# A masked 3x3 convolution taken image by image in F32R high and low parts, with the second pair's norm between the first pair's batches

### What is the reference?

```python
def _L2_conv_ref(x, weight, bias):          # x: layer norm over channels of the residual stream
    TILE, THRESHOLD = 32, 1e-06
    def _tile_mask(x):
        N, C, H, W = x.shape
        xb = jnp.abs(x).reshape(N, C, H // TILE, TILE, W // TILE, TILE)
        active = xb.max(axis=(1, 3, 5)) > THRESHOLD
        m = jnp.repeat(jnp.repeat(active, TILE, axis=1), TILE, axis=2)
        return m[:, None, :, :].astype(x.dtype)
    x_sp = x * _tile_mask(x)
    y = jax.lax.conv_general_dilated(x_sp, weight, window_strides=(1, 1), padding=((1, 1), (1, 1)),
                                     dimension_numbers=('NCHW', 'OIHW', 'NCHW'))
    return y + bias[None, :, None, None]

x = x + _L2_conv_ref(_ln_c(x), L2_conv_weight, L2_conv_bias)
```

### What does the change do?

Each image gets planes of its own, in F32R, with the high part of its values (rounded to F32R by ScalarE) in partitions 0 to 63 and the rest (low part, VectorE) in 64 to 127. The weight has its high part in columns 0 to 63 and its low part in 64 to 127, both repeated for the two halves of the rows. One F32R matmul per tap and image then makes both halves of the output, which are turned back side by side and added by VectorE in two steps. The copy of the new X and the squares for the next norm move from VectorE to ScalarE. The planes' margins alone are set to zero. Norm statistics, mask and units are made for the first pair ahead of the convolution; those of the second pair come between the first pair's batches (a batch is 512 tokens' worth of both images), its scaling on GpSimd. The helpers of `layer_norm` are split into functions for one group, with the same order for the other stages.

```diff
+        planes = sb("c_planes", [P, B, Q, PADH, PADH], FR)
+        blocks, weight = sb("c_blocks", [P, K3, P], F32), sb("c_weight", [P, K3, P], FR)
+        back = ctx.enter_context(nc.psum_tensor("c_back", [P, 2, 2, BANK], F32))
+        small = turned[:, 1, 0:3 * P].rearrange("p (n k) -> p n k", k=P)
...
         @block.gpsimd
         def _(pool):
             ln.gpsimd_centre(pool)
-            pool.memset(planes[:], 0.0).then_inc(planes_zero, 1)
+            for b in range(B):
+                for margin in (planes[:, b, :, 0:PADH:PADH - 1, :], planes[:, b, :, 1:1 + HH, 0:PADH:PADH - 1]):
+                    pool.memset(margin.bitcast(F32), 0.0).then_inc(margins_set, 1)
+            pool.wait_ge(masked, 2)
+            for g in range(ln.GROUPS // 2, ln.GROUPS):
+                ln.scale_group(pool, g)
...
+            def low(u):
                 for i in range(2):
+                    dve.wait_ge(high_ready, 2 * u + i + 1)
+                    dve.tensor_tensor(unit_planes(half_rows(1), u, i), unit_turned(u, i),
+                                      unit_planes(half_rows(0), u, i).bitcast(F32), ALU.subtract).then_inc(low_ready, 1)
+
+            def halves(b):
+                dve.wait_ge(back_ready, 2 * b + 2)
+                if b >= 2:
+                    dve.wait_ge(x_stored, b - 1)
+                got = back[:, b % 2].rearrange("p i (g h c) -> p g i h c", g=4, h=2)
+                dve.tensor_tensor(sum_x[b % 2][:], batch_of(tiles, b), got[:, :, :, 0], ALU.add).then_inc(half_added, 1)
+                dve.wait_ge(half_added, b + 1)
+                dve.tensor_tensor(sum_x[b % 2][:], sum_x[b % 2][:], got[:, :, :, 1], ALU.add).then_inc(x_ready, 1)
+
+            def centre(b):
+                dve.wait_ge(x_ready, b + 1)
+                dve.tensor_reduce(total[:], sum_x[b % 2][:], AX_X, ALU.add).then_inc(total_ready, 1)
+                dve.wait_ge(total_ready, b + 1)
+                dve.tensor_scalar(mean[:], total[:], 1.0 / C, None, ALU.mult).then_inc(mean_ready, 1)
+                dve.wait_ge(mean_ready, b + 1)
+                dve.tensor_tensor(batch_of(next_tiles, b), sum_x[b % 2][:], spread(mean), ALU.subtract).then_inc(centred_ready, 1)
+
+            def variance(b):
+                dve.wait_ge(squares_ready, b + 1)
+                if b:
+                    dve.wait_ge(var_set, b)
+                dve.tensor_reduce(square_sum[:], squares[b % 2][:], AX_X, ALU.add).then_inc(square_sum_ready, 1)
+                dve.wait_ge(square_sum_ready, b + 1)
+                dve.tensor_tensor(chunk_tiles(variances, *part_of(b)), square_sum[:], share[:], ALU.mult).then_inc(var_set, 1)
+
+            for g in range(4):
+                ln.sum_group(dve, g)
+            dve.memset(share[:], 1.0 / C).then_inc(share_set, 1)
+            ln.variance(dve, 0)
+            ln.variance(dve, 1)
+            largest_of(0, 0)
+            ln.variance(dve, 2)
+            ln.variance(dve, 3)
+            ln.add_eps(dve, 0)
+            largest_of(0, 1)
+            ln.sum_group(dve, 4)
...
+            ln.invert(dve, 0)
+            largest_scaled(0)
+            ln.sum_group(dve, 5)
+            take_by_tile(0)
+            ln.sum_group(dve, 6)
+            make_mask(0)
+            ln.sum_group(dve, 7)
+            apply_mask(0)
             dve.wait_ge(masked, 1)
+            for g in range(4):
+                ln.scale_group(dve, g)
+                if g:
+                    low(2 * g - 2)
+                    low(2 * g - 1)
+            low(6)
+            low(7)
+            for g in range(4, 8):
+                ln.variance(dve, g)
+            ln.add_eps(dve, 1)
+            for b in range(BATCHES):
+                for u in units_in(b):
+                    low(u)
+                if b == 3:
+                    apply_mask(1)
+                halves(b)
+                centre(b)
+                if b:
+                    variance(b - 1)
+                if b == 0:
+                    largest_of(1, 0)
+                    largest_of(1, 1)
+                    ln.invert(dve, 1)
+                    largest_scaled(1)
+                if b == 1:
+                    take_by_tile(1)
+                if b == 2:
+                    make_mask(1)
+            variance(BATCHES - 1)
...
         @block.scalar
         def _(act):
+            def high(u):
+                act.wait_ge(turned_ready, u + 1)
+                for i in range(2):
+                    act.activation(unit_planes(half_rows(0), u, i), unit_turned(u, i), ACT.Copy).then_inc(high_ready, 1)
...
+            act.wait_ge(margins_set, 2 * B)
+            for u in range(BANDS):
+                high(u)
+            ln.deviations(act, 1)
+            act.wait_ge(bias_set, 1)
+            for b in range(BATCHES):
+                y_out(2 * b)
+                for u in units_in(b):
+                    high(u)
+                y_out(2 * b + 1)
+                if b:
+                    store_x(b - 1)
+                    square(b - 1)
+            store_x(BATCHES - 1)
+            square(BATCHES - 1)
...
         @block.tensor
         def _(pe):
...
+            def convolve(n):
+                s, q, r = part_of(n // 2)
+                if n >= 2:
+                    pe.wait_ge(y_ch_ready, n - 1)
+                for t in range(K3):
+                    y, x = q // 2 + t // 3 - 1, q % 2 + t % 3 - 1
+                    window = planes[:, 2 * s + n % 2, y % 2 * 2 + x % 2, 1 + y // 2 + 16 * r:17 + y // 2 + 16 * r,
+                                    1 + x // 2:1 + x // 2 + HH]
+                    mm = pe.matmul(conv[:, n % 2, :], weight[:, t, :], window, start=(t == 0), stop=(t == K3 - 1))
+                mm.then_inc(conv_ready, 1)
+
+            def turn_back(n):
+                b = n // 2
+                pe.wait_ge(y_ch_ready, n + 1)
+                if b >= 2:
+                    pe.wait_ge(x_ready, b - 1)
                 for g in range(4):
+                    mm = pe.transpose(back[:, b % 2, n % 2, g * P:(g + 1) * P], y_ch[:, n % 2, g * P:(g + 1) * P], k.ident[:])
                 mm.then_inc(back_ready, 1)
 
+            turn_largest(0)
+            turn_by_tile(0)
+            spread_mask(0)
+            for u in range(BANDS):
+                turn_unit(u)
+            pe.wait_ge(weight_low_set, 2)
+            pe.wait_ge(margins_set, 2 * B)
+            pe.wait_ge(low_ready, 2 * BANDS)
+            for b in range(BATCHES):
+                if b == BATCHES // 2:
+                    pe.wait_ge(low_ready, 2 * UNITS)
+                convolve(2 * b)
+                if b:
+                    turn_back(2 * b - 1)
+                for u in units_in(b):
+                    turn_unit(u)
+                convolve(2 * b + 1)
+                turn_back(2 * b)
+                if b == 1:
+                    turn_largest(1)
+                if b == 2:
+                    turn_by_tile(1)
+                if b == 3:
+                    spread_mask(1)
+            turn_back(2 * BATCHES - 1)
```

More of the change, by code:

```diff
@@ L112, in half_of, with average @@
         return buf[:, h * HALF * GT:(h + 1) * HALF * GT]
-    def scalar_squares(act, evacuate=None):
[L116 to L122, removed]
+    def average(act, g):
+        act.wait_ge(total_ready, g + 1)
+        act.activation(stat(mean, g), stat(total, g), ACT.Copy, scale=1.0 / C).then_inc(mean_ready, 1)
@@ L124, in scalar_squares, with square, deviations @@
+    def square(act, g):
+        act.wait_ge(centred_ready, g + 1)
+        act.activation(cols(n.normed, g), cols(n.centred, g), ACT.Square).then_inc(squares_ready, 1)
+    def deviations(act, h):
+        act.wait_ge(vare_ready, h + 1)
+        act.activation(half_of(std, h), half_of(vare, h), ACT.Sqrt).then_inc(std_ready, 1)
+    def scalar_squares(act, evacuate=None):
         for g in range(2):
-            average(g)
+            average(act, g)
         for g in range(GROUPS):
             if g + 2 < GROUPS:
-                average(g + 2)
@@ L129, in scalar_squares @@
-            act.wait_ge(centred_ready, g + 1)
-            act.activation(cols(n.normed, g), cols(n.centred, g), ACT.Square).then_inc(squares_ready, 1)
+                average(act, g + 2)
+            square(act, g)
             if g == HALF + 1:
-                deviations(0)
+                deviations(act, 0)
         if evacuate:
             evacuate(0)
-        deviations(1)
+        deviations(act, 1)
         if evacuate:
             evacuate(1)
-    def vector_rstd(dve, scale=None):
[L141 to L163, removed]
@@ new lines, in vector_rstd, with scale_group @@
+    def vector_rstd(dve, scale=None):
+        for g in range(HALF):
+            variance(dve, g)
+        add_eps(dve, 0)
+        for g in range(HALF, HALF + 2):
+            variance(dve, g)
+        invert(dve, 0)
+        if scale:
+            scale(0)
+        for g in range(HALF + 2, GROUPS):
+            variance(dve, g)
+        add_eps(dve, 1)
+        invert(dve, 1)
+        if scale:
+            scale(1)
```

(113 more changed lines are left out.)

85 lines of the change are left out of this document (41 added, 44 removed).

### Where does the old version spend its time?

One profiled execution on the slowest core, in us unless ns is written; L12 is line 12 of the kernel. 1 busy time (PEld: TensorE's weight loads), 2 busy tenths in 40 slices (PEclk: granted clock), 3 DMA queues, 4 the chain that ended last, 5 costly groups with the idle time before them and its releaser, 6 DMA issues. The chain is left out here.

```text
span 3655.6 us, 44875 instructions
## 1 busy us (share of the span) xinstructions
PE 3032.2 (83%) x16295; PEld 1936.5 (53%) x16295; DVE 2248.1 (61%) x3429; ACT 1174.7 (32%) x1717; POOL 1375.5 (38%) x1292
## 2 busy tenths in 40 slices
PE   5688888888888888877954985699999999999986
PEld 3376777777777777754633443244444444444444
DVE  4656666666666666658856455666666666666643
ACT  4011111111111111125532113555555455554443
POOL 2377777777777777729932001000000000000000
PEclk7888888887878787879986997699999999999998
DMA  4653333333333333310020011000000000000012
GB/s 122 141 142 105 105 104 104 104 105 104 104 105 105 104 104 105 105 47 0 0 54 7 0 32 26 0 1 1 1 1 1 1 1 1 1 1 1 1 22 79
DMA packets 147442, 195.99 MB, mean 54 GB/s; under 512 B 93540, under 2 KB 106822, under 8 KB 146823
## 3 DMA queue, kind: packets, MB, share of 16 engines
q0 software_dynamic: 55296, 151.07, 14.4%
q1 hardware_dynamic: 92039, 43.43, 5.1%
HBM read 172.90 MB, written 21.50 MB: 53 GB/s over the span
## 5 line engine op out<-in xcount | busy, mean ns | idle before, releaser
L711 POOL DMA_INDIRECT g_corners<-corner_table,g_index x1152 | 1096.8, 952 | 439.4 <-issue 350.6
L877 PE MATMUL g_turned<-ident,g_weighted 128*128 128x128 f32 (+1 forms) x5120 | 805.9, 330 | 156.8 <-DVE g_weighted L728 156.7
L877 PEld LDWEIGHTS g_turned<-ident,g_weighted 128*128 128x128 f32 (+1 forms) x5120 | 772.9, 233 | 224.9 <-DVE g_weighted L728 186.5
L1936 DVE TENSOR_REDUCE a_piece_max<-a_pieces 128x1 f32<-128x1024 f32 x492 | 601.9, 1223 | 359.1 <-PE a_pieces L1755 356.6
L1904 ACT ACTIVATE a_probs<-a_scores 128x1024 f32<-128x1024 f32 x512 | 503.2, 1020 | 581.1 <-PE a_scores L1831 580.6
L728 DVE TENSOR_TENSOR g_weighted<-g_corners,g_weight_now 128x2304 f32<-128x2304 f32 x128 | 327.0, 2555 | 306.9 <-DMA g_corners<-corner_table,g_index 297.7
L1787 PE MATMUL a_outs<-a_probs,a_value 128*64 128x512 f32 x2048 | 495.7, 605 | 0.0
L928 ACT ACTIVATE g_sample_t<-g_turned 128x512 f32<-128x512 f32 x128 | 76.4, 597 | 947.2 <-PE g_turned L877 947.2
L1741 POOL COPY a_value<-layer_normed 128x1008 f32<-128x1008 f32 x8 | 8.2, 1026 | 974.7 <-PE a_outs L1787 954.5
L1828 PE MATMUL a_scores<-a_query_hh,a_key 128*128 128x512 f32 x1024 | 318.3, 431 | 3.7 <-DVE a_query_hh L1947 1.9
L885 PE MATMUL g_product<-g_w_conv,g_sample_t 128*128 128x64 f32 (+1 forms) x1280 | 187.8, 284 | 107.7 <-ACT g_sample_t L930 107.7
(11 more groups left out here) (326 smaller groups left out, 3325.5 us busy)
## 6 DMA issues: line engine op xcount, KB each, us to landing
g_corners<-corner_table,g_index POOLq DMA_INDIRECT x1152, 2.8
corner_table<-deform_normed SPq DMA_DIRECT2D x256, 64.0 KB, 1.8
e_w<-in_L_ffn_weight_dram SPq DMA_DIRECT2D x3, 2080.0 KB
load_x<-in_x_dram SPq DMA_DIRECT2D x4, 1024.0 KB, 7.3
out_dram<-store_x SPq DMA_DIRECT2D x16, 256.0 KB, 2.0
e_sel<-in_sel_dram SPq DMA_DIRECT2D x3, 512.0 KB
w_proj<-in_proj_dram SPq DMA_DIRECT2D x1, 768.0 KB, 5.1
c_weight<-in_conv_w_dram SPq DMA_DIRECT2D x1, 576.0 KB
```

The source lines that it names most:

```text
L711: pool.indirect_dma_start(corners[r][:, t].rearrange("p k c -> p (k c)"), None, rows[s], bass.IndirectOffsetOnAxis(ap=index_now[r][:, t:t ...
L877: mm = pe.matmul(turned[0:part, h * P:(h + 1) * P], weighted[s % 2][:, n, at], k.ident[:], start=(n == 0), stop=(n == 3))
L1936: dve.tensor_reduce(piece_max[:, a, h:h + 1], banks.rearrange("p e q -> p (e q)"), AX_X, ALU.max, negate=True).then_inc(done, 1)
```

### How fast was the old version?

| | |
|---|---|
| median of 3 runs | 3655.86 us (3655.72 to 3665.82) |
| profiled execution, own time | 3657.37 us |
| its span in the profile | 3655.6 us |
| mean granted TensorE clock | 0.873 |
| busy, whole span | PE 3032.2, DVE 2248.1, ACT 1174.7, POOL 1375.5 us |
| masked convolution, first to last VectorE instruction | 1975.42 to 2175.02 us |

### Did it help?

The edit saved 0.94% of the run time.

The kernel with the change took 3625.26 us in the median of six runs (3613.72 to 3629.81), the kernel before 3657.02 (3655.72 to 3665.82): ratio 0.9906, 95% interval 0.9892 to 0.9921. That is 32 us less, short of the 46 us forecast, and 2 us inside the upper end of the forecast range (3627).

The account below looks back on a forecast made before the run. The stage was taken to be bound by its convolution on TensorE; -59 +10 -14 +5 (other pair's turns between batches) +10 +3 +3 -4 = -46 us gave 3610 us, range 3597 to 3627.

Parts of the forecast that it names:

- The cost of a matmul: Convolution: 288 F32R matmuls of 512 columns at about 0.225 us take 65 us instead of 124, saving 59.
- the strongest way to the other side: Convolution: F32R gains nothing on strided windows, 0.43 us each as before, 59 us not saved; total about 3669 us.
- Turning back twice as much: Convolution's output: turning back doubles to 128 transposes, +10 us.
- Waits on the second mask: Batches 1 to 3: the new chain for the second mask makes TensorE wait about 10 us.
- The start of the convolution: Ahead of the convolution: only the first pair is normalised, so it starts near 2017 rather than 2030.8, 14 us saved.
- Waits on low parts in batches 4 to 7: Batches 4 to 7: VectorE needs about 7.2 us a batch against TensorE's 6.6, +3 us.
- Granted clock: Convolution: clock lost after TensorE's waits, and VectorE waiting on GpSimd, together +3 us.
- The tail: After the last turn back: 5.3 us against 8.9, 4 saved, as the last two batches no longer queue.

Follow-up runs that it names:

- the F32 kernels: Changed kernel with F32 convolution on pairs of images, no low parts, interleaved: stage 204.2 us; the same with the second mask's chain ahead of the halves: 182.8 us.
- the one with the maxima ahead: Changed kernel with the second pair's maxima, reciprocal deviations and their product made before VectorE waits for the first batch's halves: stage 162.1 us, ratio 0.9892 to before.
- the F32 kernel: Changed kernel with F32 convolution on pairs, interleaved: stage 204.2 us; with the mask's four pieces moved ahead of the halves 182.8 us.

### Why was the prediction right in direction and range, and 12 us too hopeful?

The main cause: the F32R matmuls on images alone. With them and no interleaving, all of both pairs' norm, mask and turning done ahead of the convolution, the stage took 166.0 us against 200.7 before and 166.5 with the whole change; its loop was 48.5 us shorter than before. The interleaving of the second pair's norm, on the F32 convolution, made the stage 204.2 us. So the gain of 34.2 us in the stage (of 32 us in the median of the kernel, 3657.0 to 3625.3) is there without the interleaving, which as it is ordered here is worth nothing beside it. Not all of the 34 us is F32R's, though: setting only the planes' margins to zero let one VectorE instruction finish in 0.20 us that had stood for 4.47 behind GpSimd's 7.81 us of zeroing, and with the copy of X and the squares on ScalarE the tail of the F32 kernels was 7.2 us and not 9.5. These two parts were in every changed kernel and were not undone alone; by these rows they are worth up to 7 us. The whole time landed 2 us inside the range's upper end, while whole times of one kernel spread over 16 us (3613.7 to 3629.8), so that it fell inside was in part luck.

Point by point, with what the traces show in place of each forecast:

- **The cost of a matmul: right.** I forecast 0.225 us for an F32R matmul of 512 columns over the padded planes, hence 65 us for 288 of them against 124 for 288 records of F32. Where the loop runs full, one image's nine matmuls and four transposes repeat every 2.64 us; less 0.59 for the transposes that is 0.228 a matmul, 65.6 us in all. The strided windows cost nothing, so the strongest way to the other side (no gain from F32R) did not happen. The Trainium skill's page "FP8 and Floating Point Precision" (section "TensorE Precision Notes") says that true FP32 takes four passes through the array as products of high and low parts; here an F32 matmul took 0.86 us (two records 0.43 us apart) and an F32R one 0.228, a ratio of 3.8, which is near four if an F32R matmul is one pass; that it is one, no run here shows.
- **Turning back twice as much: right.** +10 us forecast; busy 19.7 us against 10.0.
- **Waits on the second mask: right in size, and not seen for what they are.** 10 us forecast, 5.6 + 1.5 + 2.3 = 9.4 measured. I booked them as the price of the chain. They were the price of its place in VectorE's queue: with its four pieces moved ahead of the point where VectorE waits for each batch's turned-back result, no such wait was left and the stage took 158.8 us.
- **The start of the convolution: wrong, 7 us of the 12.** I forecast it 14 us sooner in the stage than before; it came 6.8 sooner (48.6 against 55.4 us). I added up VectorE's work at its undisturbed means, which ends at about 2014.5 by the forecast's own terms (the mask at 1998.5, four scale steps of 1.2 and 16 low parts of 0.7); the other 2.5 us up to its 2017 stand on nothing that it names. The making of the weight's low part, 3.13 us of VectorE ahead of the mask, was in no term. In the trace the mask was applied 25 us into the stage and not 23, two scale steps took 3.85 us together where 2.36 is what they take with GpSimd at rest, and then VectorE stood idle 4.94 us, since ScalarE had to square GpSimd's last centred group and wait for the margins before it could write the first high part:

```profile
2005.12 3.85 DVE L175 TENSOR_TENSOR layer_normed<-c_centred,c_rstd 128x1024 f32<-128x1024 f32 x2
...
2010.67 2.58 POOL L1511 MEMSET c_planes<- 128x272 f32 x8
2010.76 1.06 ACT L123 ACTIVATE layer_normed<-c_centred 128x1024 f32<-128x1024 f32 x1 [2.81 <-POOL c_centred L111]
2013.28 2.47 ACT L1653 ACTIVATE c_planes<-c_turned 64x512 fp32r<-64x512 f32 x4 [1.47 <-POOL c_planes L1511]
2013.91 2.86 DVE L1560 TENSOR_TENSOR c_planes<-c_turned,c_planes 64x512 fp32r<-64x512 f32 x4 [4.94 <-ACT c_planes L1653]
```

  These are the timeline's lines of the kernel after (start, us; in brackets the idle time before and what ended it). With the margins set first and each mean one group earlier, the convolution started 1.8 us sooner; the rest of what that freed went into collisions of VectorE with GpSimd.
- **Waits on low parts in batches 4 to 7: undersized by 2.6 us.** +3 forecast, 3.4 + 2.2 = 5.6 measured. VectorE runs without a gap there, a batch every 6.8 us, and starts late, so its backlog falls on TensorE ahead of batch 8 (counted from 0), the first of the second pair, in one wait of 3.4 us.
- **Granted clock: undersized by 4 us.** +3 us was forecast for the clock and for VectorE waiting on GpSimd. The loop from the first matmul to the last turn back lasted 111.9 us; 16 batches of 5.28, eight units of 0.63, and waits of 9.4 and 5.6 leave 7.4 (worked out, not measured by itself). Some 6 of them can be seen as slow matmuls: the 18 with which the convolution begins, after a stretch at a granted clock of 0.50 (the 1.2 GHz level), were spread over 5.7 us and not 4.1; the nine after the 5.6 us wait took 3.73 us against 2.44 later, the nine after the last mask turn 3.90; and after the 3.4 us wait 18 matmuls and four transposes were spread over 6.4 us against 4.7.
- **Not counted:** TensorE's old waits on ScalarE's output copy, 2.7 us in the loop before, are 0.3 after the change.
- **The tail: right.** From the last turn back to the next stage 6.0 us against 9.5; 4 saved was forecast.

The terms add up: 6.8 us less ahead of the convolution, 23.9 less in its loop (135.8 to 111.9), 3.5 less behind it make the 34.2. What was left out of the sum altogether is that the interleaving's two sides must be compared: it takes 24.1 us from ahead of the convolution (72.7 to 48.6 us) and adds 24.6 to the loop (87.3 to 111.9), of which 5 is work that only moves and 15.0 waits; the rest is probably clock. With the mask's chain out of the way the same interleaving was worth 7.2 us (158.8 against 166.0).

Settled only in part: why the unchanged code ahead of the stage ends anywhere between 1967 and 1984 us from one profile to the next. Up to 6.6 us of it arise in the stage just ahead, which takes 94.9 us (from its first variance step) in the kernel before, 95.1 in the kernel with the change and 88.5 in the one with the maxima ahead. The same 20 us of it, 59.5 us into that stage, in the kernel before and in the one with the maxima ahead (window, length, busy us of PE, PEld, DVE, ACT and POOL, granted clock, DMA share, GB/s):

```profile
1940.00:1960.00 20.00, 15.87 (x217) 11.87 (x209) 3.86 (x10) 3.84 (x5) 0.00 (x0) 0.67 0.01 2
```

```profile
1939.90:1959.90 20.00, 15.85 (x216) 13.26 (x209) 8.42 (x22) 3.45 (x5) 0.00 (x0) 0.91 0.01 2
```

The granted clock is 0.67 in one and 0.91 in the other, for the same code; 32 matmuls that begin some 2 us ahead of these stretches took 3.32 us in one and 1.93 in the other. The rest of the 17 us lies further ahead. Why the clock differs stays open; it blurs whole times by more than most of the differences here.

### What carries over to other kernels?

A convolution in F32 on TensorE can be split into F32R high and low parts, packed into the unused half of rows and columns, at about half its matmul time. In this stage that was most of the gain, after 10 us more of turning back and 22 us of VectorE's work for the low parts. When work is moved between the batches of a full engine, write down for each piece where it stands in the helper's queue: put it ahead of the wait for that batch's result, not behind it. The same four pieces moved up were worth 7.7 us here and 21.4 us in the F32 kernel. And judge an overlap by both sides, what it takes from ahead and what the loop grows by. When kernels are told apart by one profile each, look first at the matmuls behind equal waits: here they alone made 1 to 2 us.

### What did the hardware show that I had not expected?

VectorE lost time to GpSimd in operations far smaller than GpSimd's. With GpSimd centring a group (about 1.9 to 2.5 us each) a tensor_scalar on 2x4 values took 0.77 us against 0.16, the subtraction of two weight operands in SBUF 3.13 us for two against 1.54, and two scale steps 3.85 to 4.07 against 2.36; sums and maxima (one input in SBUF) kept their 1.2 and 2.28 us. In the loop the mean of 8 values a partition took 1.38 us while GpSimd scaled the second pair:

```profile
2063.12 7.49 POOL L175 TENSOR_TENSOR layer_normed<-c_centred,c_rstd 128x1024 f32<-128x1024 f32 x4 [49.86 <-DVE c_rstd L1555]
...
2069.25 1.38 DVE L1579 TENSOR_SCALAR c_next_mean<-c_next_total 128x8 f32<-128x8 f32 x1
...
2077.24 0.17 DVE L1579 TENSOR_SCALAR c_next_mean<-c_next_total 128x8 f32<-128x8 f32 x1
```

The Trainium skill's page "SBUF — State Buffer" (section "Who interferes with whom") says that a VectorE instruction with two SBUF inputs contends with a GpSimd one that reads SBUF, that copies and tensor_scalar can contend as well, and that a reduction never does on this chip. The rows above agree on all three. The largest such loss was in the kernel before: a tensor_scalar on 128x64 values stood for 4.47 us beside GpSimd's 7.81 us of zeroing, where it takes 0.20 alone, though that GpSimd instruction reads nothing. A sum of VectorE's time at undisturbed means is therefore a lower bound wherever GpSimd works beside it.
